# Attention products cut into 32x32 tiles of the array, the last expert's outputs chunk by chunk, and each slot's weight addresses from one tensor

## The chip, the cores and the metric

The kernel runs on one core of a Trainium2 chip. The metric is device time in microseconds of the whole kernel, one launch; lower is better. TensorE is called PE below, VectorE DVE, ScalarE ACT, GpSimd POOL, and SyncE, which issues nearly all DMAs, SP.

## What is computed

A block of two layers on x of 4 batches x 512 tokens x 128 features, with a context of 154 keys, of which the last ones are masked out in the first attention.

```python
x = x + L0_xattn(layernorm(x), ctx, ctx, mask)   # 16 heads of 8 features, masked keys
x = x + L0_ffn(layernorm(x))      # BitNet linear, depthwise convolution, silu, BitNet linear
x = x + L1_xattn(layernorm(x), ctx, ctx, Wq, bq, Wk, bk, Wv, bv, Wo, bo)   # 16 heads, no mask
x = x + L1_ffn(layernorm(x))      # top 2 of 8 experts, 128 -> 512 -> 128, exact gelu

scores = einsum('bhqd,bhkd->bhqk', q, k) / sqrt(8)
probs  = softmax(scores)          # over 154 keys, for each of 512 tokens and 16 heads
ctx    = einsum('bhqk,bhkd->bhqd', probs, v)
```

## The kernel before

**Tiling of the attentions.** The scores of a head stand with keys on partitions and 512 tokens along the free axis, one PSUM bank each. 154 keys are 128 main keys and 26 rest keys. Four heads are a group, and a group's four rests, padded to 32 keys each, share one bank, head j of the group on partitions 32j to 32j+31. So a group of four heads makes five banks: four main (one per head) and one rest. The features of a head (its query, 32 rows with the split parts and the token's maximum) lie on 32 partitions, head j of its group on rows 32j to 32j+31.

SCORE_ORDER lists the 20 banks of a batch and attention, rests first: rest 0, rest 1, the eight main ones of groups 0 and 1, rest 2, rest 3, the eight of groups 2 and 3. `score_pair(b, l, k)` makes two of them (k is 0 to 9; l is 0 for the first, masked attention and 1 for the second). Pairs 0 and 5 are rests. A main bank is one product on a 32-row by 128-column tile of the array (L2018), a rest bank is one product on the full 128x128 array (L2015), whose weights `k_rest` are zero outside four 32x32 blocks on the diagonal. In the first attention each bank then gets the mask added by a full 128x128 product of `mask_diag` (a constant diagonal) with `m_key` (L2021). Pairs alternate between banks 0, 1 and 2, 3: `score_pair` waits until the exponentials of the pair before last are out. ACT takes each pair with one `Exp` of 128x1024 (L956) into `probs`, a ring of 16.

`weighted_rest(b, l, g)` (L2035) and `weighted_main(b, l, g)` (L2043) multiply probabilities with the values into bank 4 + g % 2: four products on 128-row by 32-column tiles, one for each head of the group; the operands are f32. `v_rest` is zero outside the 32 rows of its head. ACT copies each finished group out (`copy_outputs`, L963), and `outputs_by_token` (L2057) transposes them; DVE normalises (L1598, L1600).

**Operands.** ACT makes `k_main` (L910) and `k_rest` (L913, four copies of 32x128 each) for each batch and attention; POOL sets the zeros once. POOL casts the mask that SP loads into `m_key`.

**Software pipeline.** `period(p)` for p = -1 to 3 writes out each engine's program by hand: the first attention of batch p+1, the feed-forward part and second attention of batch p, and projection, routing and experts of batch p-1. PE's order of instructions is the order of the code. Some idle places on PE are filled with products nobody reads (`keep_busy`, L1808).

**Experts.** Batches 0 to 2 go through sorted slots: 15 tiles of 128 slots per batch, each a transposition (L1948), an "up" step of four chunks with four products each (L1961 to L1964), a gelu on ACT, and a "down" step (L1974). The expert of a tile is known only at run time: `first` is a register with the address of its first weight column, and the high and low half of the weights stand in two tensors, `ew1_hi` and `ew1_lo`. Batch 3 is dense: all eight experts for all tokens, `hidden_step` (L1865 to L1867) and `output_step` (L1882 to L1884, 12 products for each of four token tiles per expert). DVE cuts the hidden values into high and low parts (L1395, L1401; `dense_halves`) and sums the weighted outputs of an expert, four adds (L1506). `output_step` of an expert waits at its first tile until all four chunks are cut and until the sums of the expert two before have been taken (`y_used`).

Of the kernel before, what the change touches and what calls it, by code (L numbers as in the profile page):

```python
# [39 lines left out]
P = 128  # L40
# [6 lines left out]
QUAD = 32  # L47
# [13 lines left out]
               (2, None), (3, None), *((g, j) for g in (2, 3) for j in range(PER_GROUP))]  # L61

# [112 lines left out]
def build(nc, x, ctxt, ctx_km, mask_tm, mask_t, w1t, conv_w, conv_b, w2t, wq_t, bq, wk_t, bk_col, wv_t, kv_bias_in,  # L175
          wo_t, bo, cent, wp, wpt, bp, bp_col, moe_w1, moe_b1, moe_w2, moe_b2, ident_in, blocks_in, iota_in, out):
    with ExitStack() as ctx:
# [9 lines left out]

        ident = sb("ident", [P, P])
# [39 lines left out]
        ew1_hi = sb("ew1_hi", [P, EXPERTS, HIDDEN], F16)  # L228
        ew1_lo = sb("ew1_lo", [P, EXPERTS, HIDDEN], F16)
# [12 lines left out]


# [4 lines left out]
        k_rest = [sb(f"k_rest{l}", [P, GROUPS, P], F16) for l in range(2)]  # L248
# [170 lines left out]
        s_pool_set = sem("s_pool_memset")  # L419
# [26 lines left out]
        masks = sig("masks_converted", 2)  # L446
        kb_ready = [sig(f"k_blocks_ready{l}", 3) for l in range(2)]
# [3 lines left out]
        k_ready = [sig(f"k_operands_ready{l}", 1 + PER_GROUP) for l in range(2)]  # L451
# [94 lines left out]
        def _(sp):  # L546
# [84 lines left out]
            for b in range(2, BATCH):  # L631
                load_keys(b)
                load_x(b)
            load_slots(0)
# [18 lines left out]
        def _(pool):  # L653

            nc.gpsimd.memset(ones16[:], 1.0).then_inc(s_sort_pool, 1)
            for t in k_rest:
                nc.gpsimd.memset(t[:].rearrange("p a b -> p (a b)").bitcast(F32), 0.0).then_inc(s_pool_set, 1)
# [4 lines left out]
            for j in range(PER_GROUP):  # L662
                pool.wait_ge(s_pool_values, 3 + j)
                nc.gpsimd.memset(v_rest[0][QUAD * j:QUAD * j + REST, j::PER_GROUP, HD:HD + 1],
# [7 lines left out]
            def set_second_values():  # L672
# [14 lines left out]
                for j in range(PER_GROUP):  # L687
                    rows = slice(QUAD * j, QUAD * j + REST)
                    then(nc.gpsimd.memset(k_feat[1][rows, 1, :, shift], 1.0))
                    then(nc.gpsimd.memset(v_rest[1][rows, j::PER_GROUP, HD:HD + 1], 1.0))  # L690
# [127 lines left out]
        def _(act):  # L818
# [85 lines left out]
            def k_operands(b, l):  # L904
# [3 lines left out]
                if b == 0:  # L908
                    act.wait_ge(s_pool_set, 2)
                nc.scalar.activation(k_main[l][:], src[:, 0], ACT.Copy).then_inc(k_ready[l].sem, 1)  # L910
                for j in range(PER_GROUP):
                    quad = slice(QUAD * j, QUAD * (j + 1))
                    nc.scalar.activation(k_rest[l][quad, :, quad], src[quad, 1, :, quad],  # L913
                                         ACT.Copy).then_inc(k_ready[l].sem, 1)

            def values(b, l, src):
# [9 lines left out]
                for j in range(PER_GROUP):  # L926
                    quad = slice(QUAD * j, QUAD * (j + 1))
                    nc.scalar.activation(v_rest[l][quad, j::PER_GROUP, 0:HD], v_by_head[quad, 1, j::PER_GROUP],
# [63 lines left out]
            def period(p):  # L992
# [84 lines left out]
                else:  # L1077
# [6 lines left out]
                    nc.scalar.activation(ew1_hi[:].rearrange("p e f -> p (e f)"), ew1_raw, ACT.Copy,  # L1084
# [715 lines left out]
        def _(pe):  # L1800
# [224 lines left out]
            def weighted_rest(b, l, g):  # L2025
# [3 lines left out]
                if g >= 2:  # L2029
                    wait(pe, o_out[l], b, g - 1)  # L2030
# [467 lines left out]
```

## Time and profile before

| | |
|---|---|
| time, median of 3 runs | 505.11 us (504.26 to 506.3) |
| span of the profiled execution | 497.6 us |
| that execution's own time | 499.34 us |
| PE busy | 457.8 us, 92% of the span |
| DVE busy | 349.7 us, 70% |
| ACT busy | 284.5 us, 57% |
| POOL busy | 109.2 us, 22% |

The span runs from the first to the last instruction in the profile; the own time of the same execution is 1.7 us more. Busy time is the union of an engine's instructions. PE's 92% includes the products of `keep_busy`. A row of a timeline gives start and duration in us, engine, line of the kernel, operation, output and inputs, shapes and how many instructions the row gathers; in brackets stands how long the engine was idle before it and what released it.

### The profile page before, as it was taken

What the parts mean: (1) busy time and instruction counts of PE and PEld (TensorE: products, weight loads), DVE (VectorE), ACT (ScalarE), POOL (GpSimd) and SP (SyncE); (2) the same over time, 40 slices, a digit from 0 to 9 for tenths busy, and PEclk for the clock granted to TensorE, in tenths of its full rate; (3) what the DMA queues carried; (4) which work ended last, traced back from release to release, by engine and by line L of the source; (5) the groups of instructions that cost most, each with busy time, mean ns of one, the idle gap of its engine ahead of it and who ended that gap; (6) DMA issues with size and microseconds to landing.
All of it is one profiled execution on the core that took longest, in us unless ns stands there. A gap on an engine that the chain in (4) does not pass through costs nothing.

```text
span 497.6 us, 10566 instructions
## 1 busy us (share of the span) xinstructions
PE 457.8 (92%) x3770; PEld 257.7 (52%) x3770; DVE 349.7 (70%) x1117; ACT 284.5 (57%) x500; POOL 109.2 (22%) x147
## 2 busy tenths in 40 slices
PE   5999998999999999979899999999988889898995
PEld 1324433342445343234535888247976239795775
DVE  6889778699589779868877536136778244734786
ACT  2366537635844771862577445846456775448762
POOL 4710301040310104055100600082106410006110
PEclk9999999999999999999999999999999999899999
DMA  7793100000100000003000111210002410011000
GB/s 203 183 315 101 39 1 3 0 22 0 41 1 0 1 3 21 1 11 108 5 1 1 46 43 39 79 33 13 22 29 80 123 39 22 10 37 47 13 21 23
DMA packets 31978, 22.19 MB, mean 45 GB/s; under 512 B 5672, under 2 KB 28472, under 8 KB 31928
## 3 DMA queue, kind: packets, MB, share of 16 engines
q1 hardware_dynamic: 29528, 17.90, 12.5%
q0 software_dynamic: 1536, 3.15, 2.1%
q8 instruction: 32, 0.52, 0.4%
q10 hardware_dynamic: 864, 0.47, 0.4%
q14 instruction: 18, 0.15, 0.1%
HBM read 13.98 MB, written 7.54 MB: 43 GB/s over the span
## 4 chain that ended last, share of the span: by engine, by line
PE 61%; DVE 23%; ACT 12%; issue 2%; POOL 1%; DMA 1%; ACTq 0%; DVEq 0%; POOLq 0%
PE ps L1974 9%; DVE q_feat L1591 9%; PE ps L2035 5%; PE ps L2043 4%; ACT probs L956 4%; PE ps L2021 3%; PE ps L1808 3%; PE ps L2018 3%; PE ps L2074 2%; PE ps L2057 2%; PE ps L1962 2%; PE ps L1961 2%; DVE top L1643 2%; PE ps L1964 2%; PE ps L1963 2%
## 5 line engine op out<-in xcount | busy, mean ns | idle before, releaser
L1591 DVE TENSOR_REDUCE q_feat<-ps 128x6 f16<-128x924 f32 (+1 forms) x96 | 93.2, 1015 | 30.6 <-PE ps L2074 19.8
L956 ACT ACTIVATE probs<-ps 128x1024 f32<-128x1024 f32 x80 | 79.9, 1029 | 21.0 <-PE ps L2021 11.9
L1808 PE MATMUL ps<-ones,ident 128*128 128x512 f16 x171 | 48.5, 396 | 6.7 <-DVE minus_round L1187 4.7
L1974 PE MATMUL ps<-ew,hidden 128*128 x360 | 51.0, 287 | 1.0 <-ACT hidden L890 1.0
L1974 PEld LDWEIGHTS ps<-ew,hidden 128*128 128x128 f32 x360 | 44.4, 194 | 3.0 <-issue 2.0
L1961 PE MATMUL ps<-tile_hot,eb_rows 128*128 128x128 f16 x180 | 39.7, 221 | 3.2 <-ACT slot_t L871 3.1
L871 ACT ACTIVATE slot_t<-ps 128x256 f16<-128x256 f16 x45 | 17.2, 383 | 41.0 <-PE ps L1948 41.0
L1962 PE MATMUL ps<-slot_t,ew_hi 128*128 128x128 f16 x180 | 39.9, 222 | 0.2
L946 ACT ACTIVATE q_op<-ps 128x512 f16<-128x512 f16 x32 | 19.0, 594 | 36.1 <-PE ps L2095 36.1
L1963 PE MATMUL ps<-slot_t,ew_hi 128*128 128x128 f16 x180 | 39.6, 220 | 0.0
L1964 PE MATMUL ps<-slot_t,ew_lo 128*128 128x128 f16 x180 | 39.5, 219 | 0.0
L722 POOL DMA_INDIRECT y_back<-slots_out,places x24 | 25.4, 1059 | 61.6 <-DMA slots_out<-hidden 55.1
L2074 PE MATMUL ps<-k_blocks,q_hi_t 64*128 64x462 f16 (+1 forms) x192 | 33.0, 344 | 5.9 <-DVE q_feat L1591 3.7
L711 POOL DMA_INDIRECT slots_in<-rows,places x24 | 24.2, 1007 | 59.0 <-DVE tile_e L1438 52.4
L2035 PE MATMUL ps<-probs,v_rest 128*32 128x512 f32 x256 | 34.1, 604 | 1.0 <-ACT o_t L963 0.9
L2043 PE MATMUL ps<-probs,v_main 128*32 128x512 f32 x256 | 33.7, 598 | 0.5
L880 ACT ACTIVATE hidden<-ps 128x512 f32<-128x512 f32 x45 | 26.8, 595 | 10.9 <-PE ps L1964 10.9
L730 POOL TENSOR_TENSOR k_blocks<-k_t,half_blocks 128x462 f16<-128x462 f32 (+1 forms) x12 | 10.1, 871 | 98.6 <-DVE kv L1580 98.6
L1401 DVE TENSOR_TENSOR probs<-probs 128x512 f16<-128x512 f32 x28 | 18.8, 691 | 16.9 <-ACT probs L850 16.6
L2018 PE MATMUL ps<-q_op,k_main 32*128 32x512 f16 x128 | 24.8, 384 | 4.2 <-ACT probs L956 4.0
L978 ACT ACTIVATE probs<-ps 128x512 f32<-128x512 f32 x16 | 9.5, 596 | 32.7 <-PE ps L2131 32.7
L963 ACT ACTIVATE o_t<-ps 128x512 f32<-128x512 f32 x32 | 19.3, 602 | 12.7 <-PE ps L2043 12.6
(334 smaller groups left out, 1009.7 us busy)
## 6 DMA issues: line engine op xcount, KB each, us to landing
slot_rows<-slots_in SPq DMA_DIRECT2D x9, 256.0 KB, 3.3
slots_out<-hidden SPq DMA_DIRECT2D x9, 256.0 KB, 2.3
hidden<-moe_w_dram SPq DMA_DIRECT2D x1, 2048.0 KB, 9.9
slots_in<-slot_rows SPq DMA_DIRECT2D x2, 960.0 KB, 7.0
out_dram<-y_sum SPq DMA_DIRECT2D x4, 256.0 KB, 2.7
x_in<-x_dram SPq DMA_DIRECT2D x3, 256.0 KB, 2.9
slot_rows<-slots_in SPq DMA_DIRECT2D x3, 192.0 KB, 3.9
slots_out<-hidden SPq DMA_DIRECT2D x3, 192.0 KB, 2.1
```

What stands on the lines that cost most here:

```text
L956: nc.scalar.activation(probs[:, slot:slot + 2, :], bank(2 * (k % 2), 2).rearrange("p (c t) -> p c t", c=2), ACT.Exp).then_inc(exped[l].sem, 1)
L1591: nc.vector.tensor_reduce(shift[:, :, h0:h0 + n], scores.rearrange("p s (h k) -> p s h k", k=KEYS), AX_X, ALU.max, negate=True).then_inc(m ...
L1808: nc.tensor.matmul(bank(i), ident16[:], ones16[:].unsqueeze(1).broadcast_to([P, TILES, P]), start=True, stop=True)
L1961: nc.tensor.matmul(dst[:, cols], eb1_rows[:, c], hot, start=True, stop=False)
L1962: nc.tensor.matmul(dst[:, cols], w_high, x_high, start=False, stop=False)
L1963: nc.tensor.matmul(dst[:, cols], w_high, x_low, start=False, stop=False)
L1964: mm = nc.tensor.matmul(dst[:, cols], w_low, x_high, start=False, stop=True)
L1974: mm = nc.tensor.matmul(slot_out_bank(m, k)[:, at:at + D], slot_hidden[:, k % 2, c], ew2_flat[:, c * D:][:, bass.ds(first_of[m, k], D)], s ...
L2018: mm = nc.tensor.matmul(dst, k_main[l][rows, g], q_op[rows, g], start=True, stop=(l == 1))
L2035: nc.tensor.matmul(bank(4 + g % 2)[QUAD * j:QUAD * (j + 1), :], v_rest[l][:, 4 * g + j, :], probs[:, n % RING, :], start=True, stop=False, ...
L2043: mm = nc.tensor.matmul(bank(4 + g % 2)[QUAD * j:QUAD * (j + 1), :], v_main[l][:, 4 * g + j, :], probs[:, n % RING, :], start=False, stop= ...
L2074: mm = nc.tensor.matmul(bank(2 * (m % 2) + s)[:, 0:n * KEYS], q_hi_t[rows, t * P:(t + 1) * P], k_blocks[l][rows, h0:h0 + n, :].rearrange(" ...
```

## The change

Five edits. (1) The rest scores of a group become four products of 32x32 on the array, on eight different places of the array for the two groups of a pair: `rest_strip` says on which 32 partitions a head's rest keys lie (in groups 1 and 3 strips are exchanged by two), and `k_rest` keeps only 32 columns per group, filled by one copy on ACT in place of four. (2) The mask of a bank becomes four products of 32x32. The second bank of a main pair reads `m_swapped`, the mask with its partition halves exchanged, which SP makes with two DMAs of 64x512 in each batch. (3) `weighted_rest` is called once for two groups, with eight products of 32x32 that read only the 32 rows on which a head's rest lies. (4) The outputs of the dense batch's last expert run chunk by chunk over the four token tiles. (5) `ew1_hi` and `ew1_lo` become halves of one tensor, and the addresses of all eight weight blocks of an up step are computed ahead.

```diff
+def rest_strip(h):
+    return h % PER_GROUP ^ 2 * (h // PER_GROUP % 2)
...
-        k_rest = [sb(f"k_rest{l}", [P, GROUPS, P], F16) for l in range(2)]
+        k_rest = [sb(f"k_rest{l}", [P, GROUPS, QUAD], F16) for l in range(2)]
...
+            def exchange_halves(b):
+                wait(sp, masks, b, 2)
+                for half in range(2):
+                    to, at = (slice(h * P // 2, (h + 1) * P // 2) for h in (half, 1 - half))
+                    sp.dma_start(m_swapped[to], m_key[at, 0]).then_inc(swapped.sem, 16)
             def load_keys(b):
                 if b:
-                    wait(sp, masks, b - 1, 2)
+                    exchange_halves(b - 1)
...
-                for j in range(PER_GROUP):
-                    quad = slice(QUAD * j, QUAD * (j + 1))
-                    nc.scalar.activation(k_rest[l][quad, :, quad], src[quad, 1, :, quad],
-                                         ACT.Copy).then_inc(k_ready[l].sem, 1)
+                nc.scalar.activation(k_rest[l][:], src[:, 1, :, 0:QUAD], ACT.Copy).then_inc(k_ready[l].sem, 1)
...
+            def last_outputs():
+                e = EXPERTS - 1
+                wait(pe, y_used, 0, TILES * (e - 1))
+                for c in range(CH):
+                    wait_lows(pe, CH * e + c)
+                    at = e % 2 * CH + c
+                    for t in range(TILES):
...
-                            w_high, w_low = (w[:, c * P:][:, bass.ds(first, P)] for w in ew1_flat)
+                            w_high, w_low = (ew1_halves[:, bass.ds(v, P)] for v in at[c])
...
                     if j is None:
-                        mm = nc.tensor.matmul(dst, k_rest[l][:, g], q_op[:, g], start=True, stop=(l == 1))
+                        for h in range(PER_GROUP * g, PER_GROUP * (g + 1)):
+                            rows = slice(QUAD * (h % PER_GROUP), QUAD * (h % PER_GROUP + 1))
+                            copy = slice(QUAD * rest_strip(h), QUAD * (rest_strip(h) + 1))
+                            mm = nc.tensor.matmul(dst[copy, :], k_rest[l][rows, g], q_op[rows, g], start=True,
+                                                  stop=(l == 1), tile_position=(rows.start, copy.start))
...
+                    if k == 0:
+                        wait(pe, swapped, b, 32)
                     for slot, (g, j) in enumerate(pair):
-                        mm = nc.tensor.matmul(bank(2 * (k % 2) + slot), mask_diag[:], m_key[:, int(j is None)],
-                                              start=False, stop=True)
+                        for q in range(PER_GROUP):
+                            r = q ^ 2 * slot
+                            rows, keys = (slice(QUAD * n, QUAD * (n + 1)) for n in (r, q))
+                            mask = m_key[rows, 1] if j is None else m_swapped[rows] if slot else m_key[rows, 0]
+                            mm = nc.tensor.matmul(bank(2 * (k % 2) + slot)[keys, :], mask_diag[rows, rows], mask,
+                                                  start=False, stop=True, tile_position=(rows.start, keys.start))
...
-                for j in range(PER_GROUP):
+                for g in (first, first + 1):
                     n = SCORE_ORDER.index((g, None))
-                    nc.tensor.matmul(bank(4 + g % 2)[QUAD * j:QUAD * (j + 1), :], v_rest[l][:, 4 * g + j, :],
-                                     probs[:, n % RING, :], start=True, stop=False, tile_position=(0, QUAD * j))
+                    for j in range(PER_GROUP):
+                        h = PER_GROUP * g + j
+                        strip = QUAD * rest_strip(h)
+                        rows = slice(strip, strip + QUAD)
+                        nc.tensor.matmul(bank(4 + g % 2)[QUAD * j:QUAD * (j + 1), :], v_rest[l][rows, h, :],
+                                         probs[rows, n % RING, :], start=True, stop=False,
+                                         tile_position=(strip, QUAD * j))
```

PE's program in the first attention of batch 1 (period 0), from pair 4 to the second group's values, before:

```order
L2018 MATMUL ps<-q_op,k_main 128x512 x2
L2021 MATMUL ps<-m_key,mask_diag 128x512 x2
L2035 MATMUL ps<-probs,v_rest 32x512 x4
L2043 MATMUL ps<-probs,v_main 32x512 x4
L2015 MATMUL ps<-q_op,k_rest 128x512 x2
L2021 MATMUL ps<-m_key,mask_diag 128x512 x2
L1814 MATMUL ps<-ident,xn 128x128 x4
L2018 MATMUL ps<-q_op,k_main 128x512 x2
L2021 MATMUL ps<-m_key,mask_diag 128x512 x2
L2035 MATMUL ps<-probs,v_rest 32x512 x4
L2043 MATMUL ps<-probs,v_main 32x512 x4
```

The same place of the changed kernel, where L2057 is the rest scores, L2061 the main scores, L2071 the mask, L2089 and L2098 the weighted rests and mains, and L1835 the transposition that was L1814:

```order
L2061 MATMUL ps<-q_op,k_main 128x512 x2
L2071 MATMUL ps<-m_key,mask_diag 32x512 x4
L2071 MATMUL ps<-m_swapped,mask_diag 32x512 x4
L2089 MATMUL ps<-probs,v_rest 32x512 x8
L2098 MATMUL ps<-probs,v_main 32x512 x4
L2057 MATMUL ps<-q_op,k_rest 32x512 x8
L2071 MATMUL ps<-m_key,mask_diag 32x512 x8
L1835 MATMUL ps<-ident,xn 128x128 x4
L2061 MATMUL ps<-q_op,k_main 128x512 x2
L2071 MATMUL ps<-m_key,mask_diag 32x512 x4
L2071 MATMUL ps<-m_swapped,mask_diag 32x512 x4
L2098 MATMUL ps<-probs,v_main 32x512 x4
```

The order of the steps is kept; each mask and rest has eight small products in place of two full ones, and the second group's call of the weighted rests is gone, since the first now makes both.

PE's program in the second attention of batch 0, from the pairs after the transposed input to the last values, before:

```order
L2018 MATMUL ps<-q_op,k_main 128x512 x2
L2035 MATMUL ps<-probs,v_rest 32x512 x4
L2018 MATMUL ps<-q_op,k_main 128x512 x2
L1998 MATMUL ps<-wkv_s,ctx_t 128x256 x2
L2035 MATMUL ps<-probs,v_rest 32x512 x4
L2018 MATMUL ps<-q_op,k_main 128x512 x2
L2043 MATMUL ps<-probs,v_main 32x512 x8
```

The same place of the changed kernel (L2037 is the projection of keys and values that was L1998):

```order
L2061 MATMUL ps<-q_op,k_main 128x512 x4
L2037 MATMUL ps<-wkv_s,ctx_t 128x256 x2
L2061 MATMUL ps<-q_op,k_main 128x512 x2
L2089 MATMUL ps<-probs,v_rest 32x512 x8
L2098 MATMUL ps<-probs,v_main 32x512 x8
```

The rests of groups 2 and 3 have moved from behind pairs 7 and 8 to behind the last pair, and stand there once.

PE's program at the first up step of a slot, its first chunk and a half, before:

```order
L1961 MATMUL ps<-tile_hot,eb_rows 128x128
L1962 REGISTER_ALU
L1962 ISA
L1962 MATMUL ps<-slot_t,ew_hi 128x128
L1963 MATMUL ps<-slot_t,ew_hi 128x128
L1964 REGISTER_ALU
L1964 MATMUL ps<-slot_t,ew_lo 128x128
```

The same in the changed kernel, where the four products are L2000 to L2003:

```order
L2000 MATMUL ps<-tile_hot,eb_rows 128x128
L2001 REGISTER_ALU
L2001 ISA
L2001 MATMUL ps<-slot_t,ew_halves 128x128
L2002 MATMUL ps<-slot_t,ew_halves 128x128
L2003 ISA
L2003 MATMUL ps<-slot_t,ew_halves 128x128
```

The register steps stay at the same places and as many as before, nine per up step; the step ahead of the low weights has changed its kind in each chunk from a plain register operation to the fused one (ISA).

## Rows read from the trace of the kernel before

**Rows 1.** The page: busy time, share of the span and instructions; the chain's shares.

```profile
PE 457.8 (92%) x3770; PEld 257.7 (52%) x3770; DVE 349.7 (70%) x1117; ACT 284.5 (57%) x500; POOL 109.2 (22%) x147
PE 61%; DVE 23%; ACT 12%; issue 2%; POOL 1%; DMA 1%; ACTq 0%; DVEq 0%; POOLq 0%
```

**Rows 2.** The timeline of PE, 84 to 88.5 us, in the first attention of batch 1.

```profile
84.68 0.39 PE L2018 MATMUL ps<-q_op,k_main 32*128 32x512 f16 x2 [0.20 <-ACT probs L956]
85.00 0.61 PE L2021 MATMUL ps<-m_key,mask_diag 128*128 128x512 f16 x2
85.53 1.07 PE L2035 MATMUL ps<-probs,v_rest 128*32 128x512 f32 x8
86.42 1.04 PE L2043 MATMUL ps<-probs,v_main 128*32 128x512 f32 x8
87.39 0.61 PE L2015 MATMUL ps<-q_op,k_rest 128*128 128x512 f16 x2
87.83 0.59 PE L2021 MATMUL ps<-m_key,mask_diag 128*128 128x512 f16 x2
```

**Rows 3.** The timeline of ACT and DVE, 94 to 103 us, end of the same attention.

```profile
94.00 3.07 ACT L956 ACTIVATE probs<-ps 128x1024 f32<-128x1024 f32 x3 [1.76 <-PE ps L2021]
...
98.05 0.17 DVE L1270 COPY cent_t<-ps 128x8 f32<-128x8 f32 x1 [2.08 <-PE ps L2415]
98.45 4.43 DVE L1573 SCALAR_TENSOR_TENSOR ew_lo<-hidden,ew_hi 128x4096 f16<-128x4096 f32 x1
```

**Rows 4.** The timeline of DVE, 26 to 46 us, in the first attention of batch 0.

```profile
28.09 0.16 DVE L1199 TENSOR_SCALAR w_mean<-ps 128x2 f32<-128x2 f32 x1 [1.81 <-PE ps L2271]
...
45.10 0.56 DVE L1598 RECIPROCAL denom<-ps 128x64 f32<-128x64 f32 x1 [0.21 <-PE ps L2057]
```

**Rows 5.** The timeline of DVE, 162 to 185 us, in the first attention of batch 2.

```profile
169.99 0.69 DVE L1317 TENSOR_REDUCE r<-z_sq 128x4 f32<-128x512 f32 x1 [1.01 <-DVE xn L1548]
...
184.50 0.56 DVE L1598 RECIPROCAL denom<-ps 128x64 f32<-128x64 f32 x1 [1.32 <-PE ps L2057]
```

**Rows 6.** The timeline of PE, 199 to 217 us, end of the second attention of batch 1.

```profile
216.25 0.62 PE L1983 MATMUL ps<-ident,k_feat 128*128 128x128 f16 x8 [2.17 <-DVE kv L1580]
```

**Rows 7.** The timelines of PE and ACT, 391 to 405 us, second attention of batch 3.

```profile
394.41 1.06 PE L2035 MATMUL ps<-probs,v_rest 128*32 128x512 f32 x8
395.41 0.39 PE L2018 MATMUL ps<-q_op,k_main 32*128 32x512 f16 x2
...
397.37 1.02 ACT L956 ACTIVATE probs<-ps 128x1024 f32<-128x1024 f32 x1 [0.51 <-PE ps L2015]
...
402.78 1.02 ACT L956 ACTIVATE probs<-ps 128x1024 f32<-128x1024 f32 x1 [0.65 <-PE ps L2018]
```

**Rows 8.** The timelines of DVE and PE, 489 to 495 us, the dense batch's end.

```profile
490.47 2.49 DVE L1506 SCALAR_TENSOR_TENSOR y_sum<-ps,comb_y,y_sum 128x128 f32<-128x128 f32 x9
...
494.62 0.35 DVE L1506 SCALAR_TENSOR_TENSOR y_sum<-ps,comb_y,y_sum 128x128 f32<-128x128 f32 x1 [0.32 <-PE ps L1884]
...
491.74 0.22 PE L1882 MATMUL ps<-v_rest,probs 128*128 128x128 f16 x1 [2.18 <-DVE y_sum L1506]
```

**Rows 9.** The timeline of PE, 271 to 276 us, in an up step of a slot.

```profile
273.19 0.22 PE L1961 MATMUL ps<-tile_hot,eb_rows 128*128 128x128 f16 x1
273.29 0.23 PE L1962 MATMUL ps<-slot_t,ew_hi 128*128 128x128 f16 x1
273.35 0.22 PE L1963 MATMUL ps<-slot_t,ew_hi 128*128 128x128 f16 x1
273.40 0.22 PE L1964 MATMUL ps<-slot_t,ew_lo 128*128 128x128 f16 x1
```

**Rows 10.** Stretches: us, busy and instructions per engine, then PE's granted clock, DMA.

```profile
424.00:425.80 1.80, 0.64 (x5) 0.67 (x6) 1.53 (x3) 1.06 (x3) 0.00 (x0) 1.00 0.00 0
425.80:429.30 3.50, 3.50 (x23) 3.28 (x22) 1.86 (x6) 0.90 (x2) 0.00 (x0) 0.51 0.00 0
```

**Rows 11.** DMA issues, 40 to 60 us: KB and us from issue to landing.

```profile
m_key<-mask_t_dram SPq DMA_DIRECT2D x1, 128.0 KB, 2.5
```

More of the change, by code:

```diff
@@ L61, with heads_on_strip @@
                (2, None), (3, None), *((g, j) for g in (2, 3) for j in range(PER_GROUP))]
+def rest_strip(h):
+    return h % PER_GROUP ^ 2 * (h // PER_GROUP % 2)
+def heads_on_strip(t, j):
+    heads = [h for h in range(HEADS) if rest_strip(h) == j]
+    step = heads[1] - heads[0]
+    assert heads == [j, j + step, j + HEADS // 2, j + HEADS // 2 + step]
+    halves = t.rearrange("p (a h) f -> p a h f", a=2)
+    return halves[:, :, j:j + step + 1:step]
 CONV_BANKS = (4, 5, 4, 5)
@@ L185, in sig @@
             return Signal(sem(name), per, first)
+        ew1_halves = sb("ew1_halves", [P, 2 * EXPERTS * HIDDEN], F16)
+        ew1_hi, ew1_lo = (ew1_halves[:, i * EXPERTS * HIDDEN:(i + 1) * EXPERTS * HIDDEN].rearrange(
+            "p (e f) -> p e f", e=EXPERTS) for i in range(2))
         ident = sb("ident", [P, P])
@@ L241, in build @@
         m_key = sb("m_key", [P, 2, SEQ], F16)
+        m_swapped = sb("m_swapped", [P, SEQ], F16)
         k_blocks = [sb(f"k_blocks{l}", [P, HALF_HEADS, KEYS], F16) for l in range(2)]
@@ L450, in build @@
         kf_t = [sig(f"k_features_transposed{l}", 1) for l in range(2)]
-        k_ready = [sig(f"k_operands_ready{l}", 1 + PER_GROUP) for l in range(2)]
+        k_ready = [sig(f"k_operands_ready{l}", 2) for l in range(2)]
         kv_mm = sig("kv_projected", 1)
@@ L633, in _ @@
                 load_x(b)
+            exchange_halves(BATCH - 1)
             load_slots(0)
@@ L689, in set_second_values @@
                     then(nc.gpsimd.memset(k_feat[1][rows, 1, :, shift], 1.0))
-                    then(nc.gpsimd.memset(v_rest[1][rows, j::PER_GROUP, HD:HD + 1], 1.0))
+                    then(nc.gpsimd.memset(heads_on_strip(v_rest[1][rows, :, HD:HD + 1], j), 1.0))
                 assert made[0] == SECOND_VALUES
@@ L1942, in slots_at @@
                         if m == 0 and k == 0:
-                            wait(pe, k_ready[1], p, 1 + PER_GROUP)
+                            wait(pe, k_ready[1], p, 2)
                         if (m, k) in ((0, 1), (1, EARLY)):
@@ L2088, in feature_transposes @@
                 if t == 0:
-                    wait(pe, k_ready[l], b, 1 + PER_GROUP)
+                    wait(pe, k_ready[l], b, 2)
                     wait(pe, q_hi2[l], b, 2)
@@ L2209, in period @@
                     if first:
-                        wait(pe, k_ready[0], a, 1 + PER_GROUP)
+                        wait(pe, k_ready[0], a, 2)
                     else:
@@ L2278, in period @@
                         wait(pe, x2_out, b, TILES)
+                    if p < 0:
+                        pe.wait_ge(s_bit, 3)
                     weighted_values(a, 0, 0)
@@ L2286, in period @@
                     score_pair(a, 0, 6)
-                    if p < 0:
-                        pe.wait_ge(s_bit, 3)
                     weighted_values(a, 0, 1)
@@ L2443, in _ @@
             bias_products(DENSE)
-            expert_steps(range(2 * CH, CHUNKS), range(1, TILES * EXPERTS))
+            expert_steps(range(2 * CH, CHUNKS), range(1, TILES * (EXPERTS - 1)))
+            last_outputs()
 def kernel(x, ctx_1024, mask_BxSxS2_bk1, L0_ffn_w1, L0_ffn_conv_w, L0_ffn_conv_b, L0_ffn_w2, L1_xattn_Wq, L1_xattn_bq,
```

46 lines of the change are left out of this document (24 added, 22 removed).

## The prediction

> **What bounds the kernel now.** I read the page first: PE is busy 92% of the span and carries 61% of the chain that ended last; DVE carries 23%, ACT 12% [rows 1]. So products taken away are worth something only where PE or its answer ends last, and that differs by stage. I then read the timelines of the eight attention stages and asked in each which engine has no gaps. Four patterns appear.
> - First attention of batch 0: DVE waits for PE until 28.09, then works without a gap until the normalisation at 45.10, which waited 0.21 us for PE [rows 4]. DVE's own list bounds this stage.
> - First attention of batch 1: after pair 4 PE runs without a gap; ACT is idle 1.76 us before the third-last exponentials, and DVE idles 2.08 us for a product of PE before its 4.43 us pass over the low weights [rows 3]. PE bounds it.
> - First attention of batches 2 and 3: DVE runs the routing from 169.99 until the normalisation, for which it waits 1.32 us [rows 5].
> - Second attentions: for batch 1 PE waits at the end 2.17 us for DVE's `kv` [rows 6], so PE has slack. For batches 0, 2 and 3 it is PE and ACT in turn; ACT idles 0.51 and 0.65 us for scores in batch 3 [rows 7].
>
> Last I read the dense batch's end: PE stands 2.18 us for the sums of earlier experts before the last 48 products [rows 8].
>
> **The price of a small product.** Two main scores on different row strips last 0.39 us together [rows 2], which is one product's length, so strips run side by side; the mask behind them starts 0.32 us later. The two masks take 0.53 us to the next start where the tile shape changes; rest scores take 0.44 and their masks 0.43 with no change of shape. So a full 512-column product costs about 0.215 us, a change of shape 0.1 us. Four weighted rests leave eight records, two passes for each f32 product, and take 0.89 us to the next start. Eight records one after another at f16 pace would be 1.7 us; so the four column strips run side by side, and each of their two passes takes about 0.44 us. The trace has no 32x32 tile. Bounds for eight of them: all side by side, 0.22 us in f16 and 0.87 in f32 (the row-strip pair and the column-strip four, each seen side by side); or one after another, 8 x 0.215 = 1.72 us and 8 x 0.87 = 7 us. I take side by side, since each of the two directions is shown by itself.
>
> **The sum, on PE.** Mask: 0.53 becomes 0.36 (0.22 for the columns, a little for issuing eight, and the change of shape; 0.17 less) at the eight main pairs of each first attention. Rest pair: scores and mask 0.87 become 0.43 plus a new change of shape, about 0.35 less with the mask, 0.18 less without. Weighted rests: two calls of 0.89 become one of 0.89 plus a change to the mains' shape, 0.78 less, twice per attention. A first attention saves 8 x 0.17 + 2 x 0.35 + 2 x 0.78 = 3.6 us of PE, a second 2 x 0.18 + 2 x 0.78 = 1.9, and another 0.3 where a rest no longer parts two score pairs of the same shape. Four of each: 14.4 + 8.4, about 23 us of PE's work.
>
> **What reaches the end, stage by stage.** The stages follow each other on the path.
> - First attention of batch 0: the product for which DVE waits at 28.09 comes after two pairs with their masks, 0.35 + 0.17 = 0.5 us earlier; after that DVE's list is full. 0.5.
> - Batch 1: until pair 4 ACT's exponentials set the pace and pair 0 is 0.4 earlier. From there to DVE's wait at 98.05 lie the masks of five main pairs and a rest pair (0.85 + 0.35) and one dropped call (0.89), about 2.1, of which ACT at pairs 7 to 9 leaves all but a little since it had 1.76 idle. 2.3, and the 4.43 us pass on DVE moves with it. What PE saves behind it is hidden under that pass.
> - Batches 2 and 3: ACT's order lets the squares for the routing start some 0.85 earlier, since they stand behind early exponentials; that and 0.25 of the wait at the end: 1.1 each. The rest of the 1.32 stays.
> - Second attention: batch 0 ends 1.5 earlier (then DVE's `kv` is next late), batch 1 gains 0, since PE already waits there. Batch 2: 1.7. Batch 3: 1.8, the 1.16 of ACT's idle time [rows 7] and the same again in smaller gaps, less what ACT keeps.
> Together 0.5 + 2.3 + 1.1 + 1.1 + 1.5 + 0 + 1.7 + 1.8 = 10.0 us. By the bounds: 4 if only the two firmest stages give, 14 if DVE's lists also shift.
>
> **Last outputs: 0.35 us slower.** The edit lets the products of chunks 0 to 2 start before the last chunk is cut. But before the change PE did not wait for that: it waited for the sums [rows 8], and on DVE the sums stand behind the last cut (they start at 490.47). `last_outputs` keeps the same wait, ahead of all chunks, so it starts no earlier. In the old order one tile ended every 12 x 0.056 = 0.67 us (spacing as in [rows 9]), and DVE added three of the four tiles meanwhile; the last add starts at 494.62. Now the first tile ends only with the last chunk, 491.74 + 39 x 0.056 + 0.22 = 494.1, and four adds of 0.28 follow, the last ending at about 495.3 in place of 494.97. What is late next is only the store.
>
> **Register steps: 0.8 us slower (0 to 1.7).** They stay nine per up step. The start of L1962, which has the fused kind ahead of it, comes 0.10 us after L1961 [rows 9]; L1964, with the plain kind ahead, comes 0.05 after L1963, at full pace. The change puts the fused kind there too, so up to 0.04 per chunk. It shows only where the sequencer has no lead: 12 of 45 steps run at 236 to 275 ns per chunk, the others at 223. 12 x 4 x 0.035 = 1.7 at most, nothing at least if the second step hides behind the product's issue; the middle, since neither row excludes the other.
>
> **Costed at nothing.** The copies of `k_rest` (three fewer on ACT, eight times) are covered by DVE or PE work around them; uncovered they would give 0.1 to 0.6 a piece, upwards only. POOL's memsets lie in the load phase. The DMAs of `m_swapped`: 64 KB each, two per batch; the 128 KB of `m_key` land 2.5 us after issue [rows 11]. In batch 0 the mask is cast at 14 us and SP is past its loads at about 18, so they land near 22, and pair 0 starts at 26; that cover is 4 us. In later batches the mask is ready tens of us before. On SP the new wait stands ahead of the next batch's loads, which waited for the same signal already; only the last one is new, ahead of the slots' first load, and its mask is cast long before. The early wait for `s_bit` at pair 4 of batch 0 is met: that DVE work ends at 31.2.
>
> **Sum.** -10.0 + 0.35 + 0.8 = -8.9 us. Against the profiled execution 499.34 becomes 490.4; the median of the runs shown is 5.8 higher for the same kernel, 505.11, and becomes **496.2**. By the bounds: 4 - 0.35 - 1.7 = 2 and 14 - 0.35 = 13.7 us faster.
>
> **Rivals.**
> - *One bank, one row strip at a time (slower).* All earlier row-strip pairs write different banks (the two main scores go to two banks). In the new masks, rest scores and weighted rests four row strips write one bank, on different partitions. If the array or PSUM takes them one after another, each bank's four cost 0.86 in place of 0.215: with the two banks side by side the mask is 0.86 + 0.1 and not 0.53, +0.43 for 32 main pairs, +0.95 for the eight rest pairs of the first attentions (scores and mask), +0.53 for the eight of the second; weighted rests become 4 x 0.87 = 3.5 for 1.78, +1.7, 16 times. That is 14 + 8 + 4 + 27 = 53 us more of PE, most of it on the path: about 550 us. It decides from the point where eight small products take longer than two full ones, 0.43 us, twice the side-by-side time. For it: no row shows such a case. Against: the partitions are disjoint. The Trainium skill, "TensorEngine Tiling (Array Packing)", section "Restrictions and Gotchas", states this rule: "Different row tiles cannot access same PSUM bank simultaneously". No run here shows it yet. In "TensorE: Matmul & The Clock Gate", Part 3, packs of small tiles span one product plus 4 ns per tile, with row tiles in banks of their own; by that figure, an estimate, eight take 0.25 us, near my side-by-side price. Chance 0.13.
> - *Eight go in two batches of four.* Then the mask takes 0.43 + 0.1 and the rests what they took before; nothing is gained and the small losses stay: 499.34 + 1.1, on the median's basis 506.2, or 505 with the ACT copies. For it: four at a time is the most that a row shows. Against: the two groups of four use other places of the array. 0.1.
> - *The clock falls.* In this trace PE ran at 0.51 of full clock for 3.5 us after stretches in which it was busy 0.64 of 1.80 us [rows 10]; elsewhere the grant was 1.00. The change opens more idle time in the attentions of batches 2 and 3 (PE loses 3.6 us where only 1.1 is passed on). Each such fall costs up to half of 3.5 us, if PE bounds there. Two or three falls: 499 to 501. 0.12.
> - *Only PE-bound stages pass it on.* If routing and ACT hold their places, batch 1 of the first attentions (2.3) and batches 2 and 3 of the second (3.5) remain, minus 1.1: 500.4. 0.15.
>
> **Chances.** Forecast 0.5 (its own range 493 to 499), the last two rivals 0.27, both still faster; two batches 0.1, same; one bank 0.13, slower. Within 0.5% (2.5 us, about what a measurement of this kernel can tell from no change) takes the two batches and a tail of the last rival. Faster 0.75, same 0.11, slower 0.14. The range leaves out the 550 us case and a little at each end: 492 to 506.
>
> **What would show it.** Eight records of the mask spanning about 0.25 us and main to mask to next in 0.32 + 0.36; eight weighted rests (sixteen records) in about 1 us; DVE's wait before the low weights ending 2.3 us earlier; the four last adds back to back, 0.28 apart; L2003 0.09 behind L2002 in the slower up steps; the grant staying at 1.00. Wrong would make it: masks of near 1 us or weighted rests of 3.5 (one bank), a second stretch with a clock near 0.5, or DVE's routing starting no earlier.

## The result: 0.7% faster, less than half of the forecast

| | before | changed |
|---|---|---|
| median of 12 runs each, same chip | 503.87 us (500.55 to 506.3) | 500.25 us (497.07 to 503.48) |
| ratio | | 0.9928, interval 0.99 to 0.9957 |
| span of the profiled execution | 497.6 us | 496.9 us |
| mean granted clock of PE | 0.997 | 0.973 |

The forecast was 8.9 us, the change gives 3.6 (2.2 to 5.0 by the interval). The prediction started from a median of 505.11 us, 1.2 above the one measured here. Two of its rivals name the time that was found: the one in which the clock falls (499 to 501 us) and the one in which only the stages bound by PE pass their gain on (500.4 us). The leads below tell them apart.

The two profiled executions are no equal pair. The changed one, at a clock of 0.973, is a usual one: eight of the twelve have that clock. The one before, at 0.997, is rare: of the 64 executions of the kernel before that ran beside the experiments two had 0.997, and 46 had 0.986 or less; the median is 0.986. Usually the kernel before loses clock too; its profile just does not show it.

The page of the changed kernel answers to [rows 1]:

```profile
PE 444.3 (89%) x4106; PEld 260.0 (52%) x4106; DVE 349.7 (70%) x1117; ACT 275.7 (55%) x476; POOL 108.8 (22%) x145
...
PE 48%; DVE 31%; ACT 15%; issue 4%; POOL 1%; DMA 1%; ACTq 0%; DVEq 0%; POOLq 0%
```

PE is busy 13.5 us less and its share of the chain falls from 61% to 48%. The timeline of PE in the first attention of batch 1, which answers to [rows 2]:

```profile
83.32 0.39 PE L2061 MATMUL ps<-q_op,k_main 32*128 32x512 f16 x2 [0.24 <-ACT probs L977]
83.64 0.39 PE L2071 MATMUL ps<-m_key,mask_diag 32*32 32x512 f16 x4
83.65 0.39 PE L2071 MATMUL ps<-m_swapped,mask_diag 32*32 32x512 f16 x4
83.87 1.04 PE L2089 MATMUL ps<-probs,v_rest 32*32 32x512 f32 x16
84.84 1.06 PE L2098 MATMUL ps<-probs,v_main 128*32 128x512 f32 x8
85.83 0.41 PE L2057 MATMUL ps<-q_op,k_rest 32*32 32x512 f16 x8
86.06 0.40 PE L2071 MATMUL ps<-m_key,mask_diag 32*32 32x512 f16 x8
```

Eight masks (the rows at 83.64 and 83.65) start within 0.02 us and last 0.40 together where one lasts 0.39. So they run side by side, though four row strips write one bank. The next products of the same shape start 0.23 us behind the masks (83.87 against 83.64), and behind eight weighted rests it is 0.97 with the change of shape. The prices of the prediction hold.

DVE does the same 1117 instructions in both kernels, so its normalisations (L1598, now L1619) are marks. Start in us from the span's start, one execution of each:

| normalisation of | before | changed | lead | lead forecast |
|---|---|---|---|---|
| batch 0, first attention | 45.10 | 44.41 | 0.7 | 0.5 |
| batch 1, first | 103.59 | 100.35 | 3.2 | 2.8 |
| batch 0, second | 134.79 | 130.05 | 4.7 | 4.3 |
| batch 2, first | 184.50 | 180.35 | 4.2 | 5.4 |
| batch 1, second | 218.66 | 216.56 | 2.1 | 5.4 |
| batch 3, first | 268.37 | 265.43 | 2.9 | 6.5 |
| batch 2, second | 327.64 | 324.54 | 3.1 | 8.2 |
| batch 3, second | 406.86 | 405.10 | 1.8 | 10.0 |

Up to 130 us the forecast holds stage by stage. Then the lead is lost again. Stretches of the changed kernel at which that happens, columns as in [rows 10]:

```profile
173.20:176.50 3.30, 1.08 (x10) 0.17 (x10) 2.87 (x25) 3.23 (x10) 0.00 (x0) 1.00 0.00 0
176.50:180.50 4.00, 4.00 (x28) 3.89 (x29) 1.18 (x7) 0.13 (x1) 0.00 (x0) 0.57 0.00 0
...
208.50:212.00 3.50, 0.00 (x0) 0.00 (x0) 3.42 (x8) 0.59 (x1) 0.00 (x0) 0.82 0.00 0
210.50:218.00 7.50, 5.93 (x32) 4.88 (x32) 2.77 (x5) 1.78 (x5) 5.36 (x8) 0.54 0.01 3
...
368.50:374.50 6.00, 4.01 (x47) 2.41 (x45) 5.06 (x18) 3.69 (x11) 2.16 (x3) 1.00 0.33 100
374.50:381.50 7.00, 6.59 (x41) 4.83 (x40) 4.50 (x6) 2.20 (x5) 5.47 (x6) 0.51 0.17 56
...
490.50:494.00 3.50, 3.42 (x35) 3.15 (x32) 1.04 (x5) 0.00 (x0) 0.00 (x0) 0.52 0.01 2
```

PE stands or is partly idle (busy 1.08 of 3.30 us, 0 of 3.50, 4.01 of 6.00), then runs at 1.2 GHz where it is needed. There are six stretches at half clock up to the last product, 27 us together; in the profile before there is one. Ahead of the two that are not shown, at 30 and 272 us, PE was busy 3.20 of 3.84 and 3.04 of 4.19 us. The last 48 products run in the sixth, which starts at 490.6. Marks of DVE just ahead of the stretches and just behind them give the lead:

| half clock at | lead ahead | lead behind | lost |
|---|---|---|---|
| 30 us | 0.4 | 0.4 | 0 |
| 177 us | 5.5 | 4.2 | 1.3 |
| 211 us | 4.2 | 1.9 | 2.3 |
| 272 us | 2.9 | 1.6 | 1.4 |
| 375 us | 2.8 | -0.1 | 2.9 |

The lead is lost there, 7.9 us together, and grows between them. It also grows in stages that the rival of the PE-bound stages holds to give nothing: 1.5 us in the second attention of batch 0, 0.7 and 1.0 in the first attentions of batches 2 and 3. So that rival's 500.4 us meets the time by chance.

The wait at 208.4 us is the one of [rows 6], 1.5 us longer than before:

```profile
212.07 1.03 PE L2022 MATMUL ps<-ident,k_feat 128*128 128x128 f16 x8 [3.65 <-DVE kv L1601]
```

A mean clock of 0.973 over 496.9 us is 13.4 us of PE's full speed missing; 0.997 before was 1.5 us, and the usual 0.986 is 7.

### The profile page after: what moved, and what is told of

It reads as the page before. It is cut to its first block, busy times and chain, and to the rows that moved or that the text cites. A ratio compares the mean times of both kernels' runs of the same rounds, so it can differ in the third digit from the quotient of the medians.

```text
span 496.9 us, 11209 instructions
## 1 busy us (share of the span) xinstructions
PE 444.3 (89%) x4106; PEld 260.0 (52%) x4106; DVE 349.7 (70%) x1117; ACT 275.7 (55%) x476; POOL 108.8 (22%) x145
## 4 chain that ended last, share of the span: by engine, by line
PE 48%; DVE 31%; ACT 15%; issue 4%; POOL 1%; DMA 1%; ACTq 0%; DVEq 0%; POOLq 0%
PE ps L2013 9%; DVE q_feat L1612 8%; ACT probs L977 6%; PE ps L2113 2%; PE ps L2130 2%; PE ps L2001 2%; PE ps L2000 2%; PE ps L2003 2%; DVE top L1664 2%; PE ps L2002 2%; PE ps L2136 2%; ACT L927 2%; PE ps L2098 2%; PE ps L1829 1%; DVE o_t L1675 1%
## 5 line engine op out<-in xcount | busy, mean ns | idle before, releaser
L977 ACT ACTIVATE probs<-ps 128x1024 f32<-128x1024 f32 x80 | 78.4, 1033 | 10.1 <-PE ps L2071 7.9
L2000 PE MATMUL ps<-tile_hot,eb_rows 128*128 128x128 f16 x180 | 40.1, 223 | 2.8 <-ACT slot_t L896 2.7
L2001 PE MATMUL ps<-slot_t,ew_halves 128*128 128x128 f16 x180 | 40.4, 224 | 0.1
L2003 PE MATMUL ps<-slot_t,ew_halves 128*128 128x128 f16 x180 | 40.5, 225 | 0.0
L2002 PE MATMUL ps<-slot_t,ew_halves 128*128 128x128 f16 x180 | 40.1, 223 | 0.0
L747 POOL DMA_INDIRECT y_back<-slots_out,places x24 | 25.4, 1058 | 62.3 <-DMA slots_out<-hidden 55.8
L2061 PE MATMUL ps<-q_op,k_main 32*128 32x512 f16 x128 | 24.9, 386 | 9.9 <-ACT probs L977 9.4
L2098 PE MATMUL ps<-probs,v_main 128*32 128x512 f32 x256 | 33.5, 609 | 0.0
L2130 PEld LDWEIGHTS ps<-k_blocks,q_hi_t 64*128 64x128 f16 x192 | 9.2, 93 | 34.3 <-DVE q_feat L1612 15.6
L1829 PEld LDWEIGHTS ps<-ones,ident 128*128 128x128 f16 x171 | 14.7, 100 | 22.0 <-issue 9.3
```

Source lines behind the costliest of these rows:

```text
L747: nc.gpsimd.indirect_dma_start(y_back[:, k], None, slots_out[m % 2], bass.IndirectOffsetOnAxis(ap=places[m % 2][:, k:k + 1], axis=0), boun ...
L977: nc.scalar.activation(probs[:, slot:slot + 2, :], bank(2 * (k % 2), 2).rearrange("p (c t) -> p c t", c=2), ACT.Exp).then_inc(exped[l].sem, 1)
L1829: nc.tensor.matmul(bank(i), ident16[:], ones16[:].unsqueeze(1).broadcast_to([P, TILES, P]), start=True, stop=True)
L2000: nc.tensor.matmul(dst[:, cols], eb1_rows[:, c], hot, start=True, stop=False)
L2001: nc.tensor.matmul(dst[:, cols], w_high, x_high, start=False, stop=False)
L2002: nc.tensor.matmul(dst[:, cols], w_high, x_low, start=False, stop=False)
```

## Experiments

Theory: small products gain what was forecast, and about 5 us of it are given back because PE, waiting more, falls to half clock in more places and is slow right behind them (clock theory). Rival: DVE and ACT end last nearly everywhere, and the clock falls only where PE waits anyhow (waiting theory). In each run the kernel before ran beside it on the same chip, and the ratio is to that. Gains in us below before are worked out from the ratios. The clock given with a run is that of its profiled execution.

**Fillers in the waits of the changed kernel** (`fill_after`): products that nobody reads, no longer than the waits.

```diff
+                        if p < 0:
+                            keep_busy(1, 4)
                         score_pair(a, 0, k)          # k = 2, 3, 4
...
+                    if first:
+                        keep_busy(9, 3)
                     rank_choices(m)
...
+                        if p == 1:
+                            keep_busy(15, 3)
                         wait(pe, kv_out, a, 1)
...
+                wait_lows(pe, CH * e)
+                keep_busy(8, 0)
                 wait(pe, y_used, 0, TILES * (e - 1))
```

> The changed kernel with full 128x512 products that nobody reads put where PE would wait: one ahead of each of pairs 2 to 4 of batch 0's first attention, nine ahead of the ranking of the choices in the first attentions of batches 2 and 3, fifteen ahead of the wait for the biased keys and values in the second attention of batch 1, eight ahead of the last outputs. Clock theory: the 2% that the new kernel runs at a granted clock near 0.5 are what keeps 5 us from the median; the fillers keep the clock up in those four places, the mean clock rises from 0.973 to above 0.985 and the time falls 3 to 5 us below the changed kernel's, 7 to 9 below before. Waiting theory: the gain stopped because DVE and ACT end last, the clock falls where PE waits anyway; then this kernel equals the changed one within 1 us, 3 to 4 below before.

Measured: 495.88 us, ratio 0.9876 (0.9824 to 0.9928), clock 0.982. That is 6.2 us below before, 2.6 more than the changed kernel, which is the direction of the clock theory and a little under its size; the two intervals overlap. (The changed kernel runs 27 of 497 us at half clock, which is 5.5% of its time and not the 2% of the expectation.) The falls at 177 and 211 us are gone and the last outputs run at full clock; new ones came at 46, 397 and 421 us. The fall at 30 us is gone too, but this is not shown to be the fillers' doing: `fill_one` and `old_registers`, which have no filler there, fall at 46 and 44 us in its place. PE's work has grown by 44 products of 0.22 us.

**The same in the kernel before** (`fill_before`), as control: `keep_busy(4, 3)` ahead of the ranking, 9 ahead of the keys and values, the other two as above.

> The kernel before with the same kind of fillers, shorter where its waits are shorter (four ahead of the ranking, nine ahead of the keys and values). Clock theory: it ran at a mean clock of 0.997 in its profile, so there is little to win, 0 to 1.5 us. Waiting theory: 0. If it gains as much as the fillers give the changed kernel, the falls are no product of the change.

Measured: 503.96 us, ratio 1.0027 (0.9993 to 1.0062). Fillers gain nothing there, so the 6.2 us are not what fillers do to any kernel. The reason that the expectation gives, a clock of 0.997, holds for the profile alone. The 29 executions of before beside this run have a median clock of 0.986, the twelve with fillers 0.990: the clock rose a little, and the fillers' own work took it back. At 0.990 the kernel takes 503.96 us with them (4 executions) and 501.9 without (6). So the control does not show that every fall came with the change.

**Fillers at one place** (`fill_one`): the fifteen alone.

> The changed kernel with the fifteen fillers at one place alone, ahead of the wait for the biased keys and values in the second attention of batch 1, where PE stood 3.65 us and then ran 7 us at half clock. Clock theory: the stretch of half clock from 210 to 218 us goes, the first token-maxima reductions behind it start some 2 us earlier against the reductions ahead of the wait, and the time falls 1 to 2.5 us below the changed kernel. Waiting theory: nothing changes, since DVE set the end of that wait.

Measured: 498.4 us, ratio 0.9894 (0.9862 to 0.9926), against 0.9928 of the changed kernel: 1.7 us better by the two ratios, though their intervals overlap. The place itself is clearer than the time. Its stretch answers to that of the changed kernel at 210.5 to 218 us:

```profile
212.00:218.00 6.00, 5.61 (x43) 3.37 (x42) 3.09 (x5) 2.23 (x5) 3.86 (x6) 1.00 0.00 0
```

The timeline of PE, 206 to 219 us, has the products behind the wait. In this run:

```profile
213.90 0.62 PE L2022 MATMUL ps<-ident,k_feat 128*128 128x128 f16 x8 [0.31 <-DVE kv L1601]
214.36 1.92 PE L2113 MATMUL ps<-ident,o_t 128*128 128x128 f32 x16
```

and in the changed kernel:

```profile
212.90 3.62 PE L2113 MATMUL ps<-ident,o_t 128*128 128x128 f32 x16
```

The clock holds, and the same sixteen transpositions take 1.92 us and not 3.62. From DVE's cast ahead of the wait (L1575, 211.49 us here, 209.66 in the changed kernel) to the normalisation behind it (216.31 and 216.56) it is 4.8 us in place of 6.9. That is nearly all that the lead lost at this place. DVE still ends the wait, so the waiting theory expected no change; the time was lost to the clock behind it.

**More fillers** (`fill_more`), with the last outputs and the register steps of before:

```diff
+                        keep_busy(9, 4)
                         q_transposes(a + 1, 0)       # period -1
...
-                        keep_busy(4, 6)
+                        keep_busy(4 if p else 10, 6)
...
+                    if not first:
+                        keep_busy(2, 6)              # ahead of pairs 7, 8, 9
                     score_pair(b, 1, k)
...
+                if m == DENSE:
+                    keep_busy(9, 1)
                 wait(pe, xn2_out, m, 1)
```

> The changed kernel's 32x32 products with the last outputs and the register steps as before, the fillers of the first filled kernel, and more of them where that one's clock still fell or its PE still waited: nine ahead of the query transposes of period -1, six more ahead of batch 1's output wait in period 0, two ahead of each of pairs 7, 8 and 9 in the last second attention, nine ahead of the dense batch's projection. Clock theory: the falls at 45, 397 and 421 us go as well, the mean clock rises above 0.987, and the time falls 1 to 2 us below the first filled kernel, 7 to 9 us below before. Waiting theory: no further gain.

Measured: 494.11 us, ratio 0.9823 (0.9775 to 0.9872), clock 0.990. This is 8.9 us below before (6.4 to 11.3) and the fastest kernel of the study. That it is the forecast to the decimal is chance: it has fillers to pay for, still misses 1% of the clock, and has not the two edits that the forecast put at a loss of 1.15 us. Against the first filled kernel, 0.9823 to 0.9876, the two intervals overlap. In its profile three falls remain ahead of the end, at 267, 308 and 373 us, among the slots.

**The fillers of before taken away** (`no_fillers`):

```diff
-                for _ in range(n):
+                for _ in range(n if n == 12 else 0):
```

> The kernel before without its own filler products: 159 of the 171 products that nobody reads are left out (the first 12 stay), some 34 us of PE's busy time. Clock theory: PE's time in between is needed for nothing, yet the clock falls in several more places and the time rises by 3 to 15 us; the mean clock falls below 0.95. Waiting theory: the products stood in waits or in PE's way, so the time stays or falls by up to 5 us.

Measured: 518.08 us, ratio 1.0296 (1.0253 to 1.0338), clock 0.924. PE has less work, 450.1 us busy and 3611 instructions in place of 457.8 and 3770, and the kernel is slower: all six executions, 510.66 to 519.77 us, lie above the longest of before beside them, 506.48. By the median of all six it is 13.7 us, by that of the three shortest (514.6) 10.2. The clock is 0.914 to 0.940 in the six and 0.979 to 0.986 beside them. The stretch between the normalisations of batch 2's first and batch 1's second attention:

```profile
191.50:228.00 36.50, 30.10 (x179) 10.32 (x177) 29.84 (x93) 18.73 (x32) 10.06 (x15) 0.72 0.03 8
```

and the same one in the kernel before:

```profile
184.50:218.50 34.00, 30.78 (x212) 11.61 (x210) 29.89 (x93) 18.67 (x32) 7.64 (x11) 1.00 0.03 8
```

DVE and ACT do the same 93 and 32 instructions; PE does 33 products less and the stretch is 2.5 us longer, at 0.72 of the clock. The waiting theory forbids this.

**The same clock, compared.** Every execution on record has its time and its mean granted clock. The kernel before ran 64 times beside the experiments, and the higher its clock, the shorter it ran. Medians in us, number of executions in brackets; the last column has `fill_one`, `fill_after` and `fill_more`, which share the small products:

| mean granted clock | kernel before | small products with fillers |
|---|---|---|
| 0.979 | 506.4 (5) | 498.2 (7) |
| 0.983 | 504.5 (19) | 496.1 (3) |
| 0.986 | 503.1 (18) | 495.8 (3) |
| 0.990 | 501.9 (6) | 493.4 (4) |

At equal clock the kernels with small products are 7.3 to 8.5 us shorter. A straight line through the 64 costs 0.39 us for each 0.001 of clock. The changed kernel's usual clock is 0.973, 0.013 under that of before, so by this line some 5 us are given back, and 3.6 + 5 = 8.6 us is an estimate of what the change gives at equal clock. It is an estimate because no execution of before went down to 0.973, and because the mean clock is not all that matters: the changed kernel's eight executions at 0.973 last from 498.7 to 502.15 us.

**Parts of the tiles.** `no_mask_tiles` has the masks as full products again, `no_weighted_tiles` the weighted rests as four 32-column tiles per group at their old places; both have the last outputs and register steps of before.

```diff
-                    if k == 0:
-                        wait(pe, swapped, b, 32)
...
+                        mm = nc.tensor.matmul(bank(2 * (k % 2) + slot), mask_diag[:], m_key[:, int(j is None)],
+                                              start=False, stop=True)
```

> The 32x32 tiles for rest scores and weighted rests alone: the mask as two full products again, last outputs and register steps as before. By the prediction's prices the mask is worth about 0.35 + 1.2 + 0.5 + 0.5 us of the 10.0 on the path, so at full clock this kernel would stand 7.5 below before; clock theory: it also loses part of that to falls and measures 2 to 5 us below before. If the masks were what the gain came from, it equals before.

```diff
-                    weighted_rest(b, 1, 2)
+                    weighted_rest(b, 1, 3)
...
+                    nc.tensor.matmul(bank(4 + g % 2)[QUAD * j:QUAD * (j + 1), :], v_rest[l][:, 4 * g + j, :],
+                                     probs[:, n % RING, :], start=True, stop=False, tile_position=(0, QUAD * j))
```

> The 32x32 tiles for masks and rest scores alone: the weighted rests again as four products on 32-column tiles for each group, at their old places; last outputs and register steps as before. By the prediction's prices the weighted rests are worth most of the 10.0 us, and what is left is about 3 to 4 at full clock. PE's waits are shorter than in the changed kernel, so fewer falls; clock theory: 2 to 4 us below before, about as fast as the changed kernel though it does more work. Waiting theory: clearly slower than the changed kernel, 1 to 2 us below before.

Measured: 500.85 us, ratio 0.9947 (0.9917 to 0.9978), clock 0.979, and 500.26 us, ratio 0.9936 (0.9908 to 0.9964), clock 0.979. Neither can be told from the changed kernel. The second keeps 11 us of PE's work (455.5 us busy against 444.3) for which the prediction's prices ask some 6 us on the path, and loses nothing measurable by it. The changed kernel's clock is lower (0.973 against 0.979), which fits that it gave the difference back. At the same clock there is a difference: at 0.986 `no_weighted_tiles` takes 498.4 us (3 executions) where `fill_more` takes 495.8, so the small weighted rests are worth something, though nearer 3 us than 6. Each half alone gives nearly the whole 3.6 us; in the times the halves do not add up. The profiles tell more of the masks: `no_mask_tiles` keeps a clock of 1.00 until 212 us, and its lead over before at 176 us is 2.7 where the changed kernel's is 5.5. The masks are worth 2.8 us up to there; 2.05 were expected (0.35 + 1.2 + 0.5).

**Last outputs tile by tile** (`tile_order`):

```diff
-            expert_steps(range(2 * CH, CHUNKS), range(1, TILES * (EXPERTS - 1)))
-            last_outputs()
+            expert_steps(range(2 * CH, CHUNKS), range(1, TILES * EXPERTS))
```

> The changed kernel with the last expert's outputs tile by tile as before. Prediction's step: chunk order costs 0.35 us in the tail, so this one is 0.3 to 0.4 us faster than the changed kernel, and its last add ends 3.2 us after PE's first product of the last expert, against 3.6 at full clock. Rival: chunk order gains because PE starts chunk 0 early; then this one is slower.

Measured: 500.67 us, ratio 0.9948 (0.9915 to 0.9982). The time decides nothing at 0.3 us; the profiles do. PE's first of the 48 products and DVE's adds in `fill_after`, chunk by chunk at full clock:

```profile
487.70 0.23 PE L1921 MATMUL ps<-v_rest,probs 128*128 128x128 f16 x1 [0.35 <-DVE y_sum L1527]
...
490.10 1.12 DVE L1527 SCALAR_TENSOR_TENSOR y_sum<-ps,comb_y,y_sum 128x128 f32<-128x128 f32 x4 [1.41 <-PE ps L1923]
```

and in `fill_more`, tile by tile at full clock:

```profile
485.25 0.22 PE L1907 MATMUL ps<-v_rest,probs 128*128 128x128 f16 x1 [0.45 <-DVE y_sum L1526]
...
488.13 0.35 DVE L1526 SCALAR_TENSOR_TENSOR y_sum<-ps,comb_y,y_sum 128x128 f32<-128x128 f32 x1 [0.32 <-PE ps L1909]
```

From the first product to the last add's end: 3.52 us chunk by chunk, 3.23 tile by tile, 3.23 in the kernel before [rows 8]. At half clock it is 4.75 in the changed kernel and 4.45 in `tile_order`:

```profile
489.56 0.23 PE L1919 MATMUL ps<-v_rest,probs 128*128 128x128 f16 x1 [2.09 <-DVE y_sum L1527]
...
493.00 1.31 DVE L1527 SCALAR_TENSOR_TENSOR y_sum<-ps,comb_y,y_sum 128x128 f32<-128x128 f32 x4 [2.46 <-PE ps L1921]
```

(this is the changed kernel). Chunk order costs 0.3 us either way.

**Register steps as before** (`old_registers`):

```diff
-                            w_high, w_low = (ew1_halves[:, bass.ds(v, P)] for v in at[c])
+                            w_high, w_low = (w[:, c * P:][:, bass.ds(first, P)] for w in ew1_flat)
```

> The changed kernel with the high and low first weights in two tensors again and the addresses made as before. Prediction's step: the fused register steps cost 0.8 us (0 to 1.7), so this one is 0 to 1.7 us faster than the changed kernel, and up steps that run at the sequencer's pace take 236 to 275 ns per chunk in place of some 35 ns more. Rival: the register steps cost nothing on the path, equal times, and the slow up steps are equal in both.

Measured: 499.33 us, ratio 0.993 (0.9901 to 0.9958), equal to the changed kernel. In the profiles the slower up steps differ a little: from their third to their fourth chunk it is mostly 236 to 237 ns with the old steps and 247 to 250 with the fused ones. With eleven such steps of four chunks that is about 0.5 us, an estimate that the time can neither confirm nor refute.

## Why the prediction missed

- **The price of a small product: right.** Eight side by side last 0.40 us, weighted rests take 0.97 to the next start. The rivals of one bank and of two batches fell with the first stage. The Trainium skill, "TensorEngine Tiling (Array Packing)", section "Restrictions and Gotchas", says that different row tiles cannot access the same PSUM bank simultaneously. The trace differs where the strips write different partitions of the bank: eight masks, four in each bank, last 0.40 us against 0.39 for one. The Trainium skill, "TensorE: Matmul & The Clock Gate", Part 3, adds about 4 ns per tile to one product's length. The trace agrees: the eight start within 0.02 us, 3 ns apart.
- **PE's work: right.** The forecast was 23 us less; the page shows 13.5 less. But 25.4 us of PE's busy time in the changed kernel lie in half-clock stretches and would last 12.7 at full clock; before it was 3.4, the stretch of [rows 10], and 1.7. At full clock the difference is 13.5 + 12.7 - 1.7 = 24.5 us, an estimate.
- **What reaches the end: right stage by stage at full clock.** Leads won between falls: 0.7, 2.5 and 1.5 up to 130 us (forecast 0.5, 2.3, 1.5); 0.7 and 1.0 in the first attentions of batches 2 and 3 (1.1 each); nothing in the second attention of batch 1 (0); 1.6 and 1.8 in those of batches 2 and 3 (1.7, 1.8). The sum, 9.8, was forecast as 10.0.
- **The step that failed: the sum put the clock at nothing.** It took the granted clock of the profile before, 0.997, for that of both kernels. That held only if PE's idle time did not matter, and the prediction itself turned 13 of 23 us of PE's work into idle time. [rows 10] showed what follows idle time, and the clock was kept as a rival of 0.12 with two or three falls and 4 to 6 us below before. What the runs showed in its place is that rival: in the profile six stretches at half clock and not one, of which four take back 7.9 us of the 9.8 won; between the usual executions of both kernels, 0.973 against 0.986, some 5 us. `fill_one` removes one stretch and wins its 2.1 us back, `fill_more` reaches 8.9 us below before with the same small products, and `no_fillers` shows that leaving out products that nobody reads makes a kernel 10 to 14 us slower.
- **The base, carried over without a reason.** The prediction added the 5.8 us between its profiled execution (499.34) and the median (505.11) to both kernels. By the line above 4.3 us of them are clock, 0.997 against 0.986. A profile faster than the median of its kernel was a sign that the clock varies.
- **Last outputs: right**, 0.3 us against 0.35 forecast, and for the reason given: the wait for the earlier sums stays ahead of all chunks.
- **Register steps: mis-sized**, about 0.5 us where 0.8 was forecast; the added step costs 11 to 13 ns a chunk, not 35.
- **Costed at nothing: right.** No product waited for the DMAs of `m_swapped`.

Open: which waits will be followed by a fall in a given execution. Fall places differ from profile to profile (30, 177, 211, 272, 375 and 491 us in the changed kernel; 46, 179, 271, 397, 421 and 490 in `fill_one`), and both kernels scatter over 6 us from run to run. In the kernel before that scatter follows the clock; in the changed kernel 3.5 us of it remain at one and the same mean clock. Whether the falls among the slots can be filled too was not tried.

## What to carry to other kernels

An edit that takes work from the busiest engine makes it wait more; before its saving is counted, go through the waits that it makes longer and ask what clock the products behind them will get. Put cheap products that nobody reads into the grown waits together with the edit, no longer than the wait, and measure both together: here 3.6 us became 8.9, some 0.8 of it from two edits taken back. Before a profile is taken as the base of a forecast, compare its time and its clock with those of the other executions: here it was one of the rare ones at 0.997, and comparing executions of equal clock showed the gain that the medians hid. Where two parts of an edit each give almost the whole gain, the rest is being given back somewhere, and the granted clock is one of the first rows to read.

## What the runs showed of the hardware

Products of 32x32 on four different row strips write one PSUM bank at full overlap when their partitions differ (eight in 0.40 us, 3 ns between their starts). Leaving out 159 products that nobody reads, some 34 us of PE's time at full clock, made a kernel 10 to 14 us slower, with mean granted clocks of 0.914 to 0.940 in place of 0.979 to 0.986. The same kernel on the same chip ran at mean clocks from 0.979 to 0.997, and its time went from 506.5 to 499 us with them.
